# Four counts per head, three corrections of the limit and a window of eight candidates in a top-k attention kernel

### What does this kernel compute?

```python
scores = (jnp.einsum('bihk,bjhk->bhij', qh_re, kt_re) + jnp.einsum('bihk,bjhk->bhij', qh_im, kt_im)) / math.sqrt(dh)
scores = scores * jnp.exp(log_decay)[None, None, :, :]
scores = jnp.where(tril[None, None, :, :], scores, -jnp.inf)
attn = jax.nn.softmax(scores, axis=-1)
kk = max(1, math.ceil(EPS2 * N))          # 50 of 1024
if kk < N:
    vals, _ = jax.lax.top_k(attn, kk)
    thresh = vals[..., -1:]
    mask = (attn >= thresh).astype(attn.dtype)
    masked = attn * mask
    attn = masked / jnp.maximum(masked.sum(-1, keepdims=True), 1e-09)
out = jnp.einsum('bhij,bjhd->bihd', attn, v).reshape(B, N, D)
return out @ Wo
```

### Which lines change?

The number of counts of each head goes from 3 to 4, the number of corrections from 2 to 3 (the third with 0.4 of the full step), and the window below the limit from 16 candidates to 8. `AIM` (the count aimed at) becomes 45.5 and `REACH` (how far the count may lie from it) 3.5; before they were 41.5 and 7.5. In `select` the loop over `range(0, WINDOW, 8)` has then one pass. The fourth count stands in the second half of the slot, and GpSimd makes 8 small operations for a head in place of 5.

```diff
--- before.py
+++ after.py
@@ -42,9 +42,9 @@
 NSLOT = P // DH
 MAX_ROW = len(SLOT_Q) * DH
 
-COUNTS = 3
-STEPS = (1.0, 0.5)
-WINDOW = 16
+COUNTS = 4
+STEPS = (1.0, 0.5, 0.4)
+WINDOW = 8
 AIM = TOPK - 0.5 - WINDOW / 2
 REACH = WINDOW / 2 - 0.5
 FAR = (REACH + 0.25) ** 2
@@ -488,13 +488,13 @@
         spread = sb("spread", [P, H])
         step_size = sb("step_size", [P, 2, COUNTS - 1, H])
         first_limit = sb("first_limit", [P, 2, H])
-        next_limit = sb("next_limit", [P, 2, 2, H])
+        next_limit = sb("next_limit", [P, 2, COUNTS - 1, H])
 
         scores = sb("scores", [P, NS, N])
         rest = sb("rest", [P, N])
         signs = sb("signs", [P, N], BF16)
         sums = sb("sums", [P, NR, COUNTS])
-        limit = sb("limit", [P, NR, 3])
+        limit = sb("limit", [P, NR, 6])
         rank = sb("rank_at", [P, NR])
         far = sb("far", [P, NR], BF16)
         far_rows = sb("far_rows", [1, NR])
@@ -538,8 +538,7 @@
 
         def counts_in(n, half):
 
-            return [(head, j) for head, j in ((n + 3, half), (n + 2, 2) if half == 0 else (None, 2))
-                    if head is not None and 0 <= head < HEADS]
+            return [(head, j) for head, j in ((n + 3, half), (n + 2, 2 + half)) if 0 <= head < HEADS]
 
         count_order = [c for n in range(-S_AHEAD, HEADS) for half in range(2) for c in counts_in(n, half)]
 
@@ -932,7 +931,7 @@
                             at = first_limit[:, n // H % 2, n % H:n % H + 1]
                         else:
                             act.wait_ge(s["limit_set"], counted_upto(n, j - 1))
-                            at = limit[:, n % NR, (None, 0, 2)[j]:][:, 0:1]
+                            at = limit[:, n % NR, j - 1:j]
                         if counts[0] >= 1:
                             act.wait_ge(s["counted"], counts[0])
                         counts[0] += 1
@@ -1064,11 +1063,11 @@
                             link(nc.gpsimd.tensor_tensor(first_limit[:, half, :], first_limit[:, half, :], spread[:, :], ALU.add))
 
                             last = first_limit[:, half, :]
-                            for i in range(2):
+                            for i in range(COUNTS - 1):
                                 link(nc.gpsimd.tensor_scalar(spread[:, :], step[:, i, :], -aim(t), 1.0, ALU.mult, ALU.mult))
                                 ins = nc.gpsimd.tensor_tensor(next_limit[:, half, i, :], last, spread[:, :], ALU.add)
                                 last = next_limit[:, half, i, :]
-                                if i == 0:
+                                if i < COUNTS - 2:
                                     link(ins)
                                 else:
                                     ins.then_inc(s["guess_ready"], 1)
@@ -1077,23 +1076,37 @@
 
                         return (t + 1) * P - 2 * AIM
 
+                    bases = {}
+
                     def correct(n, j):
 
                         t, r, h = n // H, n % NR, n % H
                         pool.wait_ge(s["counted"], counted_upto(n, j))
                         at = sums[:, r, j:j + 1]
-                        step = step_size[:, t % 2, min(j, 1), h:h + 1]
+                        if j > 0 and j < COUNTS - 1:
+                            pool.wait_ge(s["pool_step"], bases[n, j - 1])
+                        if j < COUNTS - 1:
+                            step = step_size[:, t % 2, j, h:h + 1]
                         if j == 0:
-                            nc.gpsimd.tensor_scalar(limit[:, r, 1:2], at, step, next_limit[:, t % 2, 1, h:h + 1], ALU.mult, ALU.add)
-                            nc.gpsimd.tensor_scalar(limit[:, r, 0:1], at, step, next_limit[:, t % 2, 0, h:h + 1], ALU.mult, ALU.add)\
+                            nexts = [next_limit[:, t % 2, i, h:h + 1] for i in range(3)]
+                            nc.gpsimd.tensor_scalar(limit[:, r, 0:1], at, step, nexts[0], ALU.mult, ALU.add).then_inc(s["limit_set"], 1)
+                            nc.gpsimd.tensor_scalar(limit[:, r, 3:4], at, step, nexts[1], ALU.mult, ALU.add)
+                            nc.gpsimd.tensor_scalar(limit[:, r, 4:5], at, step, nexts[2], ALU.mult, ALU.add).then_inc(s["pool_step"], 1)
+                        elif j == 1:
+                            nc.gpsimd.tensor_scalar(limit[:, r, 1:2], at, step, limit[:, r, 3:4], ALU.mult, ALU.add)\
                               .then_inc(s["limit_set"], 1)
-                        elif j == 1:
-                            nc.gpsimd.tensor_scalar(limit[:, r, 2:3], at, step, limit[:, r, 1:2], ALU.mult, ALU.add)\
+                            nc.gpsimd.tensor_scalar(limit[:, r, 5:6], at, step, limit[:, r, 4:5], ALU.mult, ALU.add)\
+                              .then_inc(s["pool_step"], 1)
+                        elif j == 2:
+                            nc.gpsimd.tensor_scalar(limit[:, r, 2:3], at, step, limit[:, r, 5:6], ALU.mult, ALU.add)\
                               .then_inc(s["limit_set"], 1)
                         else:
                             link(nc.gpsimd.tensor_scalar(rank[:, r:r + 1], at, k["root"][:, 0:1], k["guess"][:, t, 3:4], ALU.mult, ALU.add))
                             nc.gpsimd.tensor_scalar(far[:, r:r + 1], rank[:, r:r + 1], rank[:, r:r + 1], FAR, ALU.mult, ALU.is_gt)\
                               .then_inc(s["limit_set"], 1)
+                        if j < 2:
+                            steps[0] += 1
+                            bases[n, j] = steps[0]
 
                     def negate(n):
 
```

### What does the profiler show before the change?

The page is one execution under the profiler, slowest core; times in us unless marked ns, Lnnn a source line. Parts: engine busy times, 40 slices in busy tenths (PEclk is TensorE's granted clock), DMA queues, the critical chain, the costliest instruction groups (busy, mean ns, idle before and its releaser), DMA issues. The chain is left out here.

```text
span 4147.8 us, 72696 instructions
## 1 busy us (share of the span) xinstructions
PE 3176.8 (77%) x23504; PEld 2501.4 (60%) x23504; DVE 3166.2 (76%) x8248; ACT 2606.4 (63%) x5852; POOL 1758.7 (42%) x4119
## 2 busy tenths in 40 slices
PE   2478887777767778887777888778876688877787
PEld 1356666566656666665655666656664566666666
DVE  5677889996468888989347788899925878899961
ACT  0566678765466667777346677677735667776751
POOL 2654444432455444343245544443324544544320
PEclk8567778767777777777767787777876687887787
DMA  3000000000000000000000000000000000000000
GB/s 112 1 1 4 4 4 4 1 3 5 4 4 2 4 4 4 4 3 1 6 4 4 4 4 2 4 4 3 3 7 4 1 4 4 4 3 2 3 3 3
DMA packets 23933, 25.07 MB, mean 6 GB/s; under 512 B 6278, under 2 KB 22679, under 8 KB 23450
## 3 DMA queue, kind: packets, MB, share of 16 engines
q1 hardware_dynamic: 13198, 12.11, 1.0%
q10 hardware_dynamic: 10252, 7.39, 0.6%
HBM read 15.30 MB, written 4.19 MB: 5 GB/s over the span
## 5 line engine op out<-in xcount | busy, mean ns | idle before, releaser
L940 ACT ACTIVATE signs<-scores,limit 128x384 bf16<-128x384 f32 (+7 forms) x1024 | 792.2, 774 | 162.9 <-POOL limit L1088 83.6
L1087 POOL TENSOR_SCALAR limit<-sums,step_size,next_limit 128x1 f32<-128x1 f32 x512 | 200.9, 392 | 1476.9 <-ACT signs L940 1475.4
L1266 DVE MAX8 tops<-rest 128x8 f32<-128x384 f32 (+7 forms) x1024 | 779.6, 761 | 36.4 <-DVE rest L1259 1.2
L948 ACT ACTIVATE probs<-ring 128x512 f32<-128x512 f32 (+3 forms) x768 | 376.2, 490 | 383.5 <-PE ring L699 354.6
L698 PE MATMUL ring<-qT,kT 128*128 128x128 bf16 x2304 | 411.1, 256 | 148.0 <-ACT oT L897 88.9
L940 ACT ACTIVATE signs<-scores,first_limit 128x512 bf16<-128x512 f32 (+7 forms) x512 | 396.8, 775 | 107.1 <-ACT probs L948 95.8
L1259 DVE SCALAR_TENSOR_TENSOR rest<-scores,limit 128x512 f32<-128x512 f32 (+7 forms) x512 | 420.6, 822 | 12.8 <-DVE X L1350 2.0
L1221 DVE TENSOR_SCALAR_CACHE_REDUCE scores<-sring 128x512 f32<-128x512 f32 (+3 forms) x768 | 399.6, 543 | 36.1 <-PE sring L672 35.3
L699 PE MATMUL ring<-identb,drop 128*128 128x128 bf16 x2304 | 411.0, 256 | 0.0
L698 PEld LDWEIGHTS ring<-qT,kT 128*128 128x128 bf16 x2304 | 272.4, 119 | 213.7 <-issue 146.2
L819 PE MATMUL ring<-xgT,w 128*128 128x128 f32 x2048 | 383.6, 312 | 2.8 <-ACT unsentT L897 2.6
(11 more groups left out here) (194 smaller groups left out, 7407.5 us busy)
## 6 DMA issues: line engine op xcount, KB each, us to landing
w<-in_W ACTq DMA_DIRECT2D x2, 2048.0 KB, 11.2
X<-in_x SPq DMA_DIRECT2D x32, 128.0 KB, 2.1
out<-X SPq DMA_DIRECT2D x32, 128.0 KB, 1.7
down_rows<-in_W_con ACTq DMA_DIRECT2D x1, 1024.0 KB, 6.1
up_rows<-in_W_expT SPq DMA_DIRECT2D x1, 1024.0 KB, 11.5
w_qkv<-in_WqkvT SPq DMA_DIRECT2D x1, 768.0 KB
down_tree<-in_down_tree ACTq DMA_DIRECT2D x1, 512.0 KB
up_tree<-in_up_tree SPq DMA_DIRECT2D x1, 512.0 KB
```

Source lines behind the costliest of these rows:

```text
L940: nc.scalar.activation(signs[:, 0:width], scores[:, n % NS, 0:width], ACT.Sign, bias=at, scale=-1.0, accum_out=sums[:, n % NR, j:j + 1]).t ...
L948: nc.scalar.activation(probs[:, ex[0] % NP, 0:cw], ps[:, 0:cw], ACT.Exp, scale=1.0 / SCALE)\
L1266: nc.vector.max(tops[:, i:i + 8], left).then_inc(s["dve_step"], 1)
```

### How fast was the old version?

| | |
|---|---|
| median of 3 runs | 4144.58 us (4139.34 to 4145.34) |
| profiled execution | 4149.56 us, span 4147.8 us |
| TensorE (PE) busy | 3176.8 us, 77% |
| VectorE (DVE) busy | 3166.2 us, 76% |
| ScalarE (ACT) busy | 2606.4 us, 63% |
| GpSimd (POOL) busy | 1758.7 us, 42% |
| TensorE clock granted, mean | 0.755 |

### Faster or slower?

Slower: a run takes 11.6% more time than it did.

The changed kernel takes 4625.89 us (median of 4 runs, 4618.1 to 4636.19) against 4144.96 us: 1.116 times the time of before, interval 1.1135 to 1.119. It is 481 us slower. The profiled execution took 4636.19 us, its span is 4634.4 us.

What follows compares the result with a forecast made beforehand. VectorE was taken to bound wide heads, passing the limit to ScalarE, and the engine chain narrow ones. Some 60 us off wide heads gave about 4080 us, the branch added about 130: 4200 us predicted, range 4020 to 4400.

Steps and rivals of the forecast that it cites:

- slower likelier than faster: Whole kernel: chances of faster 0.35, within 0.2% 0.07, slower 0.58.
- without the branch: Whole kernel with the branch left out: some 60 us off the wide heads, nothing from narrow ones, about 4080 us.
- The limit passes from VectorE to ScalarE, and the wide heads come out some 60 us shorter in all: Wide heads: VectorE loses 817 us of work in all, ScalarE becomes the limit, only some 60 us come off.
- 89 of 100 us in the old slot: Wide stretch from 1900 to 2000: ScalarE rises by about 16 to 89 of 100, VectorE falls to 64.
- The fourth count has no price of its own: ScalarE: the added count's about 493 us of work limits the wide heads' gain; no separate cost is added.
- the narrow heads unchanged: Narrow heads, set by the chain between engines: one more trip between ScalarE and GpSimd, so they give nothing.
- GpSimd's operations go mostly into its idle time: GpSimd: three more operations of some 0.39 us a head, 600 us, mostly into its idle time.
- Some 30 heads in the branch, 10.3 us of VectorE each, 5 us left: Branch: some 30 of 512 heads, 10.3 us of VectorE each, some 5 us left after slack, adding about 130 us.
- The shorter selection's gain: Selection on VectorE: about 817 us of work removed, of which only some 60 us come off, in wide heads.

Runs made afterwards that it cites:

- the run of 3966 us: Kernel before with the window of 8, three counts, two corrections and FAR = 1e30 so no head takes the branch: 3966.02 us, ratio 0.9565.
- the run of 4231 us: Window of 8, three counts, no branch, plus an extra Sign count on ScalarE without a fourth count's dependences: 4231.32 us, ratio 1.018.
- that of 4406 us: Changed kernel with FAR = 1e30, so that no head ever takes the branch: 4405.7 us, ratio 1.0619.

### Why was the prediction wrong?

The forecast was 4200 us with a range of 4020 to 4400, slower likelier than faster; the kernel took 4626. The direction held, but not for the forecast's reason: without the branch it had the kernel 65 us faster than before (4080 us), and with the branch never taken the kernel was 257 us slower (1.0619 of 4145, 4402 us). Of the 426 us between 4200 and 4626, some 320 stand in that part and some 95 in the price of the branches (225 us against 130).

The main cause of the loss is the fourth count with its correction, 437 us, and in it the time that the count takes on ScalarE, 255 us; the branches, 225 us, come second, and the shorter selection gives 180 us back. The parts come from runs that add or remove one each, in per cent of the kernel before and in us of 4145:

| part | change of time |
|---|---|
| window of 8 in place of 16, with three counts and no branch | -4.35%, -180 us |
| a fourth count as plain work on ScalarE | +6.15%, +255 us |
| its dependences, without the wait below: three corrections in turn and three more GpSimd operations a head | +1.9%, +78 us |
| TensorE's wait for the later `far` | +2.5%, +104 us |
| 34 heads in the branch | +5.4%, +225 us |
| sum, as measured | +11.6%, +481 us |

Each line is uncertain by 0.2 to 0.4% of the kernel before, and its size holds for the order in which the parts are taken here: with the four counts in place the window of 8 gave back only 88 us in place of 180, and the fourth count with the window of 16 cost 345 us in place of 437. Each line may also hold some cost of TensorE's clock, which was granted lower in the longer runs and which no run separates. In the second line "plain work" is one more count over the same keys, made with the first limit, for which nothing but the next count waits. The third line is what is left between the run with the extra work alone (1.0180) and the one with four counts and no wait for `far` (1.0367).

**The limit passes from VectorE to ScalarE, and the wide heads come out some 60 us shorter in all.** The first half is right, the second is not. Here is the widest tile of the second batch (16 heads of 1024 keys, from one head's last operation on VectorE to that of the 16th after it): the stretch, then busy us of PE, PEld, DVE, ACT and POOL and the clock. The kernel before:

```profile
1860.00:1994.00 134.00, 108.41 (x914) 84.87 (x914) 127.35 (x231) 95.20 (x176) 44.42 (x101) 0.76 0.01 2
```

Window of 8, three counts, no branch:

```profile
1785.00:1906.00 121.00, 101.05 (x899) 79.56 (x901) 87.09 (x183) 95.21 (x176) 47.55 (x101) 0.82 0.01 3
```

The same with the extra count as plain work:

```profile
1904.00:2039.00 135.00, 105.96 (x885) 83.22 (x889) 87.00 (x183) 114.61 (x209) 46.80 (x101) 0.77 0.01 2
```

Four counts with all their dependences, no branch:

```profile
1994.00:2133.00 139.00, 107.72 (x880) 85.46 (x882) 86.91 (x183) 113.80 (x206) 62.52 (x144) 0.75 0.01 2
```

VectorE filled 127 of 134 us before. Relieved of 40 us it let the tile end 13 us sooner. The extra count puts 19 us on ScalarE and the tile gets 14 us longer, with ScalarE at 115 of 135, 85%. The waits in that stretch, with the extra count as plain work, tell who held up whom (us in all, times, longest):

```profile
PE ring L698 <- ACT oT L897: 6.2, 2, 3.9
PE ring L698 <- ACT scratch L971: 6.2, 3, 3.7
PE ring L599 <- ACT xn L907: 5.6, 1, 5.6
...
ACT probs L959 <- PE ring L699: 3.5, 6, 1.4
ACT qT L897 <- PE ring L682: 3.0, 1, 3.0
```

TensorE is idle for 30 us of the 135, 26 of them in gaps of over 1 us, the longest waits for ScalarE. ScalarE is idle for 20 us, some 9 of them in gaps under 0.3 us between one operation and the next and some 9 in waits for TensorE. So by the trace ScalarE sets the pace there, with 15% of its time still idle. The prediction put it at 89 of 100 us in the old slot and took that as a fit with time to spare. An estimate from the two figures: at 85% busy, 89 us of work take 105 us, so the wide heads had nothing to gain. They took 8.39 us each at 1024 keys before, 8.47 with the extra count as plain work and 8.80 with all four counts.

**The fourth count has no price of its own.** This is the step that failed. The forecast used the 493 us that the fourth count puts on ScalarE only as a bound on the gain in wide heads, and put its cost at nothing; it cost 437 us. The page of the profile gives the work in three kernels with the window of 8 and no branch: three counts, three counts and the extra one as plain work, and four counts.

```profile
PE 3062.6 (77%) x23504; PEld 2409.5 (61%) x23504; DVE 2348.3 (59%) x6712; ACT 2595.5 (65%) x5852; POOL 1759.1 (44%) x4111
```

```profile
PE 3140.2 (74%) x23504; PEld 2452.3 (58%) x23504; DVE 2348.4 (56%) x6712; ACT 3034.1 (72%) x6876; POOL 1741.1 (41%) x4111
```

```profile
PE 3207.5 (73%) x23504; PEld 2505.5 (57%) x23504; DVE 2327.0 (53%) x6712; ACT 3033.6 (69%) x6876; POOL 2331.0 (53%) x5743
```

With four counts ScalarE is busy 438 us more than with three and the span is 4405.4 - 3967.4 = 438 us longer. ScalarE's idle time, 1372 us, did not shrink at all. That it is one for one is partly chance, since the runs divide it into 255 us of work and 182 us of waits. A share of 65% busy said nothing of whether 12% more would fit.

Where it went shows by width. Mean us from one head's last VectorE operation to the next one's, heads of a tile in all batches (at 128 keys without the step from the batch before); all but the first column have the window of 8 and no branch, and the last is the time of one count, its ACTIVATE and the read of its accumulator (187 ns):

| keys | before | three counts | and extra work | four counts, no wait for `far` | four counts | one count |
|---|---|---|---|---|---|---|
| 128 | 5.64 | 5.55 | 5.76 | 6.02 | 6.21 | 0.59 |
| 256 | 4.61 | 4.33 | 4.61 | 4.87 | 5.03 | 0.69 |
| 512 | 6.99 | 6.65 | 7.06 | 7.36 | 7.66 | 0.91 |
| 768 | 8.05 | 7.66 | 8.54 | 8.51 | 8.70 | 1.12 |
| 1024 | 8.39 | 7.57 | 8.47 | 8.45 | 8.80 | 1.33 |

In the heads of 768 and 1024 keys some 70 to 80% of the plain work comes out in the time (0.88 of 1.12 us, 0.90 of 1.33), and the corrections in turn add nothing; in those of 128 and 256 keys a little over a third of the work does (0.21 of 0.59, 0.28 of 0.69), and the corrections cost as much again (0.26). The forecast had the narrow heads unchanged; those of 128 and 256 keys got 0.57 and 0.42 us longer than before. The Trainium skill, "ScalarE: Activation LUTs", section "Rules for kernel authors", puts an ACTIVATE at about 0.3 us and 0.83 ns an element. The trace agrees: 401 ns at 128 keys and 1147 ns at 1024 are 0.83 ns an element and 0.29 us. The read of the accumulator, 187 ns, comes on top in this trace.

**GpSimd's operations go mostly into its idle time.** They took it 572 us (1759.1 to 2331.0). No run takes them alone; what they cost lies within the 78 us of the third line and the 104 of the fourth. What the forecast left out is the place of the last one. With the fourth count the chain to `far` has one more trip to ScalarE and back, and it ends in the second half of the slot. Four counts, no branch, a narrow stretch in order of time (start, length, what it waited for):

```profile
1209.42 2.93 POOL L1056 TENSOR_TENSOR spread<-spread,root 128x16 f32<-128x16 f32 x1
...
1216.07 0.34 POOL L1092 TENSOR_SCALAR limit<-sums,step_size,next_limit 128x1 f32<-128x1 f32 x1
...
1216.44 0.40 ACT L939 ACTIVATE signs<-scores,limit 128x128 bf16<-128x128 f32 x1 [6.65 <-POOL limit L1092]
...
1217.39 0.40 ACT L939 ACTIVATE signs<-scores,limit 128x128 bf16<-128x128 f32 x1 [0.46 <-POOL limit L1101]
...
1218.43 0.32 POOL L1105 TENSOR_SCALAR far<-rank_at 128x1 bf16<-128x1 f32 x1
...
1218.80 0.16 PE L705 MATMUL dring<-one,far 128*1 128x1 bf16 x1 [7.63 <-POOL far L1105]
...
1219.07 0.15 DVE L1250 COPY far_rows<-dring 1x1 f32<-1x1 f32 x1 [7.46 <-PE dring L705]
```

GpSimd first works through the guesses for the next tile, 6.65 us from 1209.42 to 1216.07. Then the first correction of one head releases its second count, the third correction of the head ahead of it releases that one's fourth count, and only the rank from that count gives `far`, which begins 2.4 us after the first correction. A matmul of 0.16 us holds TensorE up for 7.63 us. Most of that is not the change's. The same head with three counts:

```profile
1097.83 0.16 PE L706 MATMUL dring<-one,far 128*1 128x1 bf16 x1 [5.26 <-POOL far L1095]
```

There TensorE waits 5.26 us behind the same guesses, and in the kernel before 4.71. The trip to the fourth count and back adds 2.4 us. Whether such a wait costs is told only by taking it away: with three counts that changed nothing (3978 against 3966 us), with four it gave 104 us back. The Trainium skill, "TensorE: Matmul & The Clock Gate", section "Step-by-step: what each phase is for", says that matmuls stay in program order and only weight loads are pulled ahead. The trace agrees: no other matmul began in the 7.63 us.

**Some 30 heads in the branch, 10.3 us of VectorE each, 5 us left.** The count was 34, so that estimate was good. The price was too low: a branch took 12.0 us of VectorE, because the heads that took it have 693 keys in the mean where the forecast went by the mean of all, 576, and 6.6 us of it were left. So this term came to 225 us and not 130 (30 heads at 5 us would be 150 to begin with). The same branch forced in 32 heads of the kernel before cost 12.0 us each. One at 1024 keys in the changed kernel:

```profile
2144.32 1.23 DVE L1279 MAX8 tops<-rest 128x8 f32<-128x1024 f32 x1
...
2145.58 1.23 DVE L1259 MAX8 tops<-scores 128x8 f32<-128x1024 f32 x1
...
2146.92 1.21 DVE L1261 MATCH_REPLACE8 rest<-tops,scores 128x1024 f32<-128x1024 f32 x1
...
2157.26 1.21 DVE L1261 MATCH_REPLACE8 rest<-tops,rest 128x1024 f32<-128x1024 f32 x1
2157.26 1.15 ACT L939 ACTIVATE signs<-scores,limit 128x1024 bf16<-128x1024 f32 x1
```

A round of MAX8 and MATCH_REPLACE8 takes 2.6 us here and there are seven, the last without its MATCH_REPLACE8, for a `drop` that TensorE will want only four heads later, and ScalarE's counts for later heads go on beside them. The slot of a head in the branch is 12.5 us longer than the same slot with the branch never taken, and the three slots behind it are 3.3, 1.9 and 1.2 us shorter (slots with no other branch near them), which fits a VectorE that has idle time to catch up with. In the kernel before the slot is 13.0 us longer and the next two only 0.7 and 0.5 us shorter.

**The shorter selection's gain.** Alone it was worth 180 us, and with four counts in place 2.1%, 88 us. The forecast's 60 us were meant as what is left of it once ScalarE sets the pace of the wide heads. Nothing was left: the fourth count, put in first, costs 345 us, and 345 - 88 is the loss of 257 us without any branch.

### What carries over to other kernels?

When work moves from the full engine to one that is 65 to 73% busy, price the added work by itself: here 58% of it (255 of 439 us) came out in the time, and 70 to 80% in the widest heads, where ScalarE set the pace at 85% busy. Ask of each new dependent step which in-order queue waits at its end, for a wait in front of a matmul of 0.16 us cost 104 us in all. And a fallback that never ran before has a price that is measured by forcing it: 12.0 us where its engine had no slack, 6.6 us where it had.

### What did the hardware show that was not expected?

TensorE's wait for GpSimd's `far` grew from 146 to 347 us in the trace, and cost nothing in the first kernel and 104 us in the second: idle time in front of one instruction is no measure of its cost until the wait is taken away.

The mean granted clock of TensorE was lower the longer the kernel took: 0.775 in the run of 3966 us, 0.755 in the kernel before, 0.753 in the run of 4231 us, 0.731 in that of 4406 us, 0.719 in that of 4634 us. TensorE does the same matmuls in all of them, and it was busy with them, in the same order, for 3063, 3177, 3140, 3208 and 3254 us, 77, 77, 74, 73 and 70% of the span. From the run of 3966 us that is 78 us more with the extra count as plain work and 145 us more with four counts. How much of the added time is the clock's and how much the waits', no run here separates.
